# Where VectorE adds the shared convolution products, and when it combines weight signs

## The edit

For a shared group, VectorE now adds the shared product from its PSUM bank to `xb` itself, and then the group's own bank; the bank is free again after the second of these additions. ScalarE's copies, GpSimd's additions and the buffers `part` are gone. In shared tiles VectorE takes the statistics of tile i+1 behind groups 0, 1 and 2 and no longer behind 2, 3 and 4, and SyncE issues the transpose of tile i+1 at group 5 and no longer at group 6. Of the 32 combinations, 24 are made where all were; the other 8 are made one at a time behind heads 17 to 24, in a third set of buffers.

```diff
--- before.py
+++ after.py
@@ -156,12 +156,14 @@
...
     g.tdn = [at(f"tdn{d}", E0 + 1792 * d, [128, 896], BF16) for d in range(3)]
     g.tup = [at(f"tup{d}", E0 + 1792 * (3 + d), [128, 896], BF16) for d in range(3)]
-    g.part = [at(f"part{k}", E0 + 10752 + 2048 * k, [128, 512], F32) for k in range(2)]
     g.pair = [at("pair0", Q, [128, 512], BF16), at("pair1", Q + 1024, [128, 512], BF16),
               at("pair2", E0 + 14848, [128, 512], BF16)]
     g.sgn_lo = [at(f"sgn_lo{k}", R + 49152 + 4096 * k, [128, 2048], FP8) for k in range(2)]
     g.sgn_hi = [at(f"sgn_hi{k}", R + 51200 + 4096 * k, [128, 2048], FP8) for k in range(2)]
     g.cmb = [at(f"cmb{k}", R + 57344 + 4096 * k, [128, 4096], FP8) for k in range(2)]
+    g.sgn_lo += [at("sgn_lo2", 6 * 8192 + 4096, [128, 2048], FP8)]
+    g.sgn_hi += [at("sgn_hi2", 6 * 8192 + 6144, [128, 2048], FP8)]
+    g.cmb += [at("cmb2", 14 * 8192 + 4096, [128, 4096], FP8)]
     g.op = [at(f"op{k}", R + 4096 * k, [128, 4096], FP8) for k in range(RING)]
     home = (1, 1.5, 3, 3.5, 5, 5.5, 7, 7.5, 0, 0.5, 2, 2.5)
     g.comb = [[at(f"comb{p}_{c}", int(8192 * home[3 * p + c]), [128, 2048], BF16) for c in range(3)] for p in range(4)]
@@ -237,7 +239,6 @@
     g.s_td = sem("s_td")
     g.s_pp = sem("s_pp")
     g.s_ps = sem("s_ps")
-    g.s_pc = sem("s_pc")
     g.s_pa = sem("s_pa")
     g.s_b1 = sem("s_b1")
     g.s_lg = sem("s_lg")
@@ -478,6 +479,13 @@
 STEPS = (1, 5, 2, 6, 3, 7, 4)
 
 
+BEFORE = 24
+
+
+def comb_buf(n):
+    return n % 2 if n < BEFORE else 2
+
+
 def step_count(og, st, p):
 
     return 320 + 28 * og + 4 * st + p + 1
@@ -571,7 +579,7 @@
                 load_bias(0)
             if i >= 1 and og == 1:
                 transpose_x(ln2_event(i - 1), g.act[i - 1])
-            if 1 <= i < 15 and og == 6:
+            if 1 <= i < 15 and og == (5 if i in SHARED else 6):
                 e.wait_ge(g.s_cv, 8 * i)
                 transpose_x(ln1_event(i + 1), g.lnT[(i + 1) % 2])
             e.wait_ge(g.s_ce, 8 * i + og + 1)
@@ -616,7 +624,7 @@
 
     def store_combination(n):
         e.wait_ge(g.s_cd, n + 1)
-        e.dma_start(out=g.w_cmb.ap()[n // 4, n % 4], in_=g.cmb[n % 2][:]).then_inc(g.s_cs[n % 2], 16)
+        e.dma_start(out=g.w_cmb.ap()[n // 4, n % 4], in_=g.cmb[comb_buf(n)][:]).then_inc(g.s_cs[n % 2], 16)
 
     e.wait_ge(g.s_ep, 128)
     e.wait_ge(g.s_lq, 32)
@@ -625,11 +633,14 @@
         e.wait_ge(g.s_sd[k], 16 * first_uses(k))
     for n in range(32):
         og, gr = divmod(n, 4)
-        if n >= 2:
-            e.wait_ge(g.s_cd, n - 1)
-        e.dma_start(out=g.sgn_lo[n % 2][:], in_=g.w_sgn.ap()[og, gr]).then_inc(g.s_cl[n % 2], 16)
-        e.dma_start(out=g.sgn_hi[n % 2][:], in_=g.w_sgn.ap()[og, gr + 4]).then_inc(g.s_cl[n % 2], 16)
-        if n >= 1:
+        if n == BEFORE:
+            store_combination(n - 1)
+            e.wait_ge(g.s_aa, 32)
+        elif n >= 2:
+            e.wait_ge(g.s_cd, n if n > BEFORE else n - 1)
+        e.dma_start(out=g.sgn_lo[comb_buf(n)][:], in_=g.w_sgn.ap()[og, gr]).then_inc(g.s_cl[n % 2], 16)
+        e.dma_start(out=g.sgn_hi[comb_buf(n)][:], in_=g.w_sgn.ap()[og, gr + 4]).then_inc(g.s_cl[n % 2], 16)
+        if n >= 1 and n != BEFORE:
             store_combination(n - 1)
     store_combination(31)
     e.wait_ge(g.s_fin, 64)
@@ -755,13 +766,6 @@
             if b % 2 == 0:
                 e.wait_ge(g.s_tr[b // 2], 16 * (ln1_event(i) + 1))
             e.tensor_add(g.pair[b][:], t[:, 1024 * b:1024 * b + 512], t[:, 1024 * b + 512:1024 * b + 1024]).then_inc(g.s_pp, 1)
-        for a in range(1, 4):
-            n = shared_count(i, a)
-            e.wait_ge(g.s_pc, n)
-            e.wait_ge(g.s_xs, 2 * i + a // 2 + 1)
-            for og in (2 * a, 2 * a + 1):
-                x = g.xb[xbuf(i)][:, og * 512:(og + 1) * 512]
-                e.tensor_add(x, x, g.part[n % 2][:]).then_inc(g.s_pa, 1)
 
     for m in range(128):
         og, gr = divmod(m % 64, 8)
@@ -964,16 +968,7 @@
 
     def ln2(i):
         rstd(g.s_var2, i + 1, 8 * i, g.lnst)
-        if i + 1 in SHARED:
-            part_copy(i + 1, 1)
         normalise_x(i, 8 * i, g.lnst, ln2_event(i))
-
-    def part_copy(i, a):
-        n = shared_count(i, a)
-        e.wait_ge(g.s_ps, n)
-        if n > 2:
-            e.wait_ge(g.s_pa, 2 * (n - 2))
-        e.copy(g.part[n % 2][:], PB[conv_bank(i, "sum", a)][:]).then_inc(g.s_pc, 1)
 
     def route_exp(kk):
         e.wait_ge(g.s_nm, kk + 1)
@@ -998,11 +993,7 @@
     scale_x(1)
     for i in range(1, 15):
         ln2(i - 1)
-        if i in SHARED:
-            part_copy(i, 2)
         ln1(i + 1)
-        if i in SHARED:
-            part_copy(i, 3)
         route_exp(i - 1)
         scale_x(i + 1)
         route_copy(i - 1, i - 1)
@@ -1366,6 +1357,8 @@
         e.wait_ge(g.s_cv, n)
         e.wait_ge(g.s_xs, 2 * i + og // 4 + 1)
         if i in SHARED and og >= 2:
+            e.wait_ge(g.s_ps, shared_count(i, og // 2))
+            e.tensor_add(x, x, PB[conv_bank(i, "sum", og // 2)][:]).then_inc(g.s_pa, 1)
             e.wait_ge(g.s_pa, 6 * (i - 1) + og - 1)
         e.tensor_add(x, x, PB[conv_bank(i, "out", og)][:]).then_inc(g.s_ce, 1)
         e.wait_ge(g.s_ce, n)
@@ -1396,7 +1389,7 @@
     for i in range(NI):
         for og in range(NOG):
             conv_epilogue(i, og)
-            s = og - (2 if i in SHARED else 3)
+            s = og - (0 if i in SHARED else 3)
             if 0 <= s <= 2 and 1 <= i < 15:
                 x_stats(i + 1, (0, 2, 5)[s], (2, 5, 8)[s])
             if 1 <= i < 15 and og == 5:
@@ -1501,28 +1494,36 @@
         cols = slice(2048 * h, 2048 * (h + 1))
         e.tensor_sub(g.act[14][:, cols], g.act[15][:, cols], g.act[14][:, cols]).then_inc(g.s_df, 1)
 
-    for n in range(32):
-        k = n % 2
+    def combine_signs(n):
+        k = comb_buf(n)
         lo = g.sgn_lo[k].ap().rearrange("p (a f) -> p a f", a=4)
         hi = g.sgn_hi[k].ap().rearrange("p (a f) -> p a f", a=4)
         b11, b12, b21, b22 = lo[:, :, 0:256], lo[:, :, 256:512], hi[:, :, 0:256], hi[:, :, 256:512]
         t = [g.cmb[k].ap()[:, 1024 * c:1024 * (c + 1)].rearrange("p (a f) -> p a f", a=4) for c in range(4)]
-        e.wait_ge(g.s_cl[k], 32 * (n // 2 + 1))
-        if n >= 2:
-            e.wait_ge(g.s_cs[k], 16 * (n // 2))
+        e.wait_ge(g.s_cl[n % 2], 32 * (n // 2 + 1))
+        if n > BEFORE:
+            e.wait_ge(g.s_cs[(n - 1) % 2], 16 * ((n + 1) // 2))
+        elif n >= 2:
+            e.wait_ge(g.s_cs[n % 2], 16 * (n // 2))
         step(e.tensor_sub(t[0], b12, b11, saturate=False))
         step(e.tensor_sub(t[1], b22, t[0], saturate=False))
         step(e.tensor_sub(t[2], b22, b12, saturate=False))
         e.tensor_sub(t[3], b21, t[1], saturate=False).then_inc(g.s_cd, 1)
-    e.wait_ge(g.s_cd, 32)
-    e.wait_ge(g.s_cs[0], 256)
-    e.wait_ge(g.s_cs[1], 256)
+
+    for n in range(BEFORE):
+        combine_signs(n)
+    for k in range(2):
+        e.wait_ge(g.s_cs[k], 16 * (BEFORE // 2))
 
     e.wait_ge(g.s_ke, 32)
     e.wait_ge(g.s_tp, 4 * 16)
     n_fin = Tally()
 
     def finish_head(kv, col):
+        if col == 12:
+            e.wait_ge(g.s_cd, 32)
+            e.wait_ge(g.s_cs[0], 256)
+            e.wait_ge(g.s_cs[1], 256)
         for hp in range(2):
             e.wait_ge(g.s_sig, n_fin.n + 1)
             step(e.tensor_mul(g.sig[hp][:], g.sig[hp][:], g.dvT[kv][:, hp * 512:(hp + 1) * 512]))
@@ -1553,6 +1554,8 @@
                         e.wait_ge(g.s_sc, 2 * (k - 1) + hp + 1)
                     e.tensor_mul(g.prod[hp][:], bank[:], g.dkT[kv][:, half]).then_inc(g.s_pr, 1)
                     n_qe.up()
+            if 1 <= h - 16 <= 32 - BEFORE:
+                combine_signs(BEFORE + h - 17)
     finish_head(7, 31)
 
     def proj_epilogue(M, og, b, i):
@@ -1787,7 +1790,7 @@
             if kind0 == "out":
                 e.wait_ge(g.s_ce, 8 * i0 + k0 + 1)
             else:
-                e.wait_ge(g.s_pc, shared_count(i0, k0))
+                e.wait_ge(g.s_pa, 2 * shared_count(i0, k0))
 
     for i in range(NI):
         for og in range(NOG):
```

## The computation

```python
x = x + s4_conv(layernorm(x))        # y = conv(u, K)[..., :L] + D * u, along the last axis (4096)
x = x + ffn(layernorm(x))            # routed scales, sign(weight) matmul, bias
x = x + attention(layernorm(x))      # qkv projection, batch 1: sequence over the first axis (2)
x = x + ffn(layernorm(x))            # the same weights again

# ffn: out = (xf * in_scale) @ sign(weight).T * out_scale + bias
# attention over two positions: heads of 128, 32 query heads, 8 key/value heads
```

## Baseline

| | |
|---|---|
| time, median of 3 runs | 3856.39 us |
| the profiled execution's own time | 3848.3 us |
| its span, slowest core | 3846.7 us |
| spans of the 8 cores | 3814.7 to 3846.7 us |
| TensorE busy (matmul) | 3703.1 us, 96% |
| VectorE busy | 1734.7 us, 45% |
| ScalarE busy | 801.9 us, 21% |
| GpSimd busy | 719.4 us, 19% |
| convolution stage, 95 to 480 us: TensorE waits for the transposed tile `lnT` | 15.3 us in 8 waits |

### One profiled run, no edit

One profiled execution on the slowest core, in us unless ns is written; L12 is line 12 of the kernel. 1 busy time (PEld: TensorE's weight loads), 2 busy tenths in 40 slices (PEclk: granted clock), 3 DMA queues, 4 the chain that ended last, 5 costly groups with the idle time before them and its releaser, 6 DMA issues.

```text
span 3846.7 us, 60762 instructions; the slowest of 8 cores (3814.7 to 3846.7 us)
## 1 busy us (share of the span) xinstructions
PE 3703.1 (96%) x21464; PEld 1888.5 (49%) x21464; DVE 1734.7 (45%) x2830; ACT 801.9 (21%) x1100; POOL 719.4 (19%) x887
## 2 busy tenths in 40 slices
PE   6999999999999998997999999999989999999998
PEld 3444444444444444443444444444444444468887
DVE  4777743433443454664222222232255344455555
ACT  4565444333111114000000000000033111111111
POOL 3333102211101100000000015443510010111110
PEclk9999999999999999998999999999999999999999
DMA  5898879878555457895444456786774544445552
GB/s 153 211 240 214 218 159 201 190 187 197 164 158 160 146 159 200 212 215 125 73 77 72 77 101 158 181 197 168 174 233 146 174 146 149 147 140 177 182 176 91
DMA packets 383431, 629.70 MB, mean 164 GB/s; under 512 B 163650, under 2 KB 165122, under 8 KB 381090
## 3 DMA queue, kind: packets, MB, share of 16 engines
q1 hardware_dynamic: 285074, 347.71, 29.7%
q0 software_dynamic: 63760, 211.01, 27.8%
q10 hardware_dynamic: 34304, 67.12, 5.4%
HBM read 551.44 MB, written 167.78 MB: 187 GB/s over the span
## 4 chain that ended last, share of the span: by engine, by line
PE 76%; DMA 9%; DVE 8%; issue 3%; ACT 2%; POOL 1%; SPq 0%; DVEq 0%; ACTq 0%; POOLq 0%
PE PB L1857 32%; PE PB L1931 14%; PE PB L2056 10%; PE PB L2152 8%; DMA sgn_hi<-w_sgn 3%; PE PB L1817 3%; PE PB L2075 3%; DMA lnT<-lnb 2%; DMA rch<-r_scr 2%; PE PB L1871 1%; DMA rq<-r_scr 1%; DVE st L1300 1%; PE PB L1763 1%; ACT lnb L946 1%; POOL wtmp L823 1%
## 5 line engine op out<-in xcount | busy, mean ns | idle before, releaser
L1857 PE MATMUL PB<-sgn,act 128*128 128x512 fp8e4 x4096 | 912.5, 380 | 2.1 <-DVE act L1393 1.1
L1931 PE MATMUL PB<-act,wa 128*128 128x512 bf16 x3584 | 785.5, 381 | 1.1 <-DVE rch L1434 1.1
L1857 PEld LDWEIGHTS PB<-sgn,act 128*128 128x128 bf16 x4096 | 389.4, 98 | 464.1 <-issue 13.6
L1931 PEld LDWEIGHTS PB<-act,wa 128*128 128x128 bf16 x3584 | 352.0, 98 | 427.0 <-issue 9.3
L1857 PE MATMUL PB<-half,act 128*128 128x512 fp8e4 x2048 | 453.2, 380 | 0.0
L2056 PE MATMUL PB<-ring,act 128*128 128x512 bf16 x2048 | 449.6, 379 | 0.1
L2056 PEld LDWEIGHTS PB<-ring,act 128*128 128x128 bf16 x2048 | 198.0, 98 | 233.9 <-issue 0.6
L1857 PEld LDWEIGHTS PB<-half,act 128*128 128x128 bf16 x2048 | 197.3, 98 | 234.1 <-issue 6.5
L1427 DVE TENSOR_TENSOR PB<-PB,osc 128x512 f32<-128x512 f32 x192 | 133.4, 695 | 367.5 <-PE PB L1857 367.5
L1017 ACT CAST osc<-PB 128x512 bf16<-128x512 f32 x186 | 97.0, 594 | 767.6 <-PE PB L1779 767.6
L1817 PE MATMUL PB<-ttoep,lnT 128*128 128x512 bf16 (+3 forms) x1152 | 231.9, 351 | 18.1 <-DMA lnT<-lnb 15.3
(11 more groups left out here) (182 smaller groups left out, 3354.5 us busy)
## 6 DMA issues: line engine op xcount, KB each, us to landing
rch<-r_scr SPq DMA_DIRECT2D x352, 256.0 KB, 4.7
r_scr<-rch SPq DMA_DIRECT2D x256, 256.0 KB, 4.6
wa<-wqkv_pk POOLq DMA_DIRECT2D x112, 512.0 KB, 5.2
xb<-x_in SPq DMA_DIRECT2D x16, 2048.0 KB, 11.0
r_scr<-xb SPq DMA_DIRECT2D x128, 256.0 KB, 3.2
ring<-wffn_pk POOLq DMA_DIRECT2D x64, 512.0 KB, 13.7
rh<-r_scr ACTq DMA_DIRECT2D x32, 1024.0 KB, 5.9
rq<-r_scr ACTq DMA_DIRECT2D x64, 512.0 KB, 5.7
```

Of the source, the lines that this page charges most:

```text
L1857: mm = e.matmul(PB[b][:], z[:, c * 128:(c + 1) * 128], w[:, cc * 512:(cc + 1) * 512], start=(c == 0), stop=(c == CH - 1))
L1931: mm = e.matmul(PB[a_order(h, hp) % 6][:], g.wa[a_slot(n)][:, cc * 128:(cc + 1) * 128], mov, start=(c == 0), stop=(c == CH - 1))
```

## On the chip

The edit cost 0.87% of the run time.

The changed kernel is slower. It took 3886.3 and 3889.2 us, the kernel before 3851.5 to 3856.4 us: a ratio of 1.0087, with a 95% interval of 1.0063 to 1.0111. The profiled execution took 3889.2 us, and its slowest core has a span of 3887.3 us.

The account below looks back on a forecast made before the run. The prediction took the convolution stage as bound by the balance of TensorE and VectorE, and the attention projections as held up by TensorE's wait for VectorE. Sum: 3856.4 - 23.9 + 3 = 3836 us, range 3814 to 3860.

Parts of the forecast that it names:

- The combinations: Attention projections: moving eight combinations between later heads removes TensorE's whole wait, 21.2 us, plus 2.7 us of lower clock: 23.9 us.
- The convolution stage: 12 shared tiles: VectorE's wait for GpSimd is traded for work of the same length, +3 us in all.
- VectorE's waits for GpSimd: Convolution stage: 32.4 of VectorE's 36.7 us idle; the change removes this wait and adds six additions a tile, 4.1 us.
- The earlier transpose: Convolution stage: with the earlier statistics it only shortens a chain that VectorE then fills; no separate size given.
- The clock: Attention projections: 48 matmuls took 12.70 us at granted clock 0.67, against 10.00 us at 1.00: 2.7 us more.
- The other side: Convolution stage: all 72 VectorE additions lengthen it by 56 us, giving 3888 us; named the strongest way to be slower.

## Looking back

### Why the prediction was wrong

The main cause of the slower kernel is VectorE's 72 additions of shared products in the convolution stage. With ScalarE's copies and GpSimd's additions put back and all else of the change kept, the last matmul of the convolution moved from 574.2 to 514.5 us (medians of 8 cores) and the kernel from 1.0087 to 0.9928 of the time before. With the copy kept and VectorE adding it, that matmul was at 550.0 us. So of the 59.7 us, 35.5 us came with the additions themselves and 24.2 us with the PSUM bank that VectorE then frees instead of ScalarE. This split is that of the early order of the statistics, and the two parts are not independent: with the late order and an earlier release the additions cost 18 us.

**The combinations, forecast at -23.9 us: the mechanism was right, the size was not shown.** The prediction took TensorE's wait of 21.2 us for VectorE in the attention projections and 2.7 us of lower clock. Moving the eight combinations alone gave a ratio of 0.9935, about 25 us, and left 1.1 us of that wait. But 21.2 us was the wait of one core; the other seven had 10.7 to 15.8 us, and at the median core the projections became 17.6 us shorter. The median of the eight spans fell by 25.9 us in that run, and 6.8 us of it lie in the stages ahead, whose code is the same. So the closeness of 25 to 23.9 may be luck.

**The convolution stage, forecast at +3 us: the step that failed.** It came out at +55.3 us. The prediction balanced means over a tile: VectorE would have 27.2 to 27.8 us of work and TensorE 27.3 us in a period of 28.1 us, so both fit, and VectorE's waits for GpSimd would be traded for work of the same length. The size of the work was about right: VectorE was busy 80% of the stretch from 200 to 400 us (160.66 us), which is 26.7 us in a period of 33.2 us. TensorE was busy 86% of it (171.88 us). Two things were wrong.

First, it took VectorE's waits for GpSimd (32.4 of 36.7 us idle) as time that the change would hand back. With ScalarE's copies and GpSimd's additions kept and only the statistics and the transpose moved forward, those waits were 3.7 us over the stage, against 53.8 us with nothing changed in it, and the last convolution matmul was at 514.5 us in both. They were slack of an engine that was not the one to end the tile; VectorE waited for TensorE instead.

Second, it left out at which points of a tile TensorE needs VectorE. There are two kinds. Five PSUM banks go round, and group 5 takes the bank of the first shared product. ScalarE's copy used to free it; now VectorE's addition for group 3 does, behind eight statistics of the next tile. TensorE waited there 46.0 us in 12 tiles, and freeing the bank one group sooner, with the same work, removed these waits and brought the last convolution matmul from 574.2 to 535.3 us. The banks for the scales of tile i-2 are the second kind: they wait for VectorE's multiplications, and with the copy kept and VectorE adding it, TensorE waited 23.4 us there. VectorE's work is not spread evenly over the tile, so a mean of 97% to 99% says nothing about its lateness at these points.

**The earlier transpose.** The prediction held that it shortens a chain. With ScalarE's copies and GpSimd's additions kept, TensorE waited for the transposed tile 10.8 to 20.6 us on the eight cores with the early order and 5.6 to 12.4 us with the late one; on each core the total became longer.

**The clock, left out.** The prediction used the granted clock for the attention and not for the convolution. The wait of 3.65 us at 300 us was followed by matmuls at a granted clock of 0.50, and 8 of them took 3.57 us that took 1.89 us later in the same tile. This cost 2.4 us of a turn that was 5.1 us longer than before; in the turn ahead of it, it cost 1.5 us. From 202 to 306 us the granted clock fell from 1.00 to 0.90.

**The other side, 3888 us.** The prediction named as the strongest way to be slower that all 72 additions lengthen the stage, 56 us. It left this outside its range, which ended at 3860 us. The time, 3886 to 3889 us, agrees, but only part of the mechanism does: the additions with the bank freed by the copy cost 35.5 us, and the rest was the bank. That 35.5 + 24.2 us comes near 56 us is luck.

### What to carry to other kernels

Idle time of an engine is not room for work as it stands: it can be slack that the next wait takes up, and work put there can make the engine late for another. Before work is moved there, ask at which instructions the busiest engine waits for that engine, and what will stand ahead of each of them. A copy out of PSUM on a third engine can look like waste and still pay, as the 24.2 us here show, because it separates the release of the bank from the queue of the engine that uses the data. A wait repeated in every tile costs its length and the lower clock behind it, here 3.65 us and 2.4 us in the turn shown.

### What the hardware showed that was not expected

A very small VectorE instruction became slow now and then. The instruction that normalises the router (128x32 elements) took 241 to 243 ns in each of its 14 executions of that stage in the kernel before. In the kernel after (min, median, max ns):

```profile
L1379 DVE TENSOR_SCALAR rout<-rexp x13: 241/634/1222, 120.4 to 508.4; 128x32 bf16<-128x32 f32 x13
```

The timeline of the kernel after has it beside GpSimd's additions of pairs:

```profile
315.17 3.37 POOL L768 TENSOR_TENSOR pair<-lnT 128x512 bf16<-128x512 bf16 x3 [28.26 <-DMA lnT<-lnb]
...
316.32 0.15 DVE L1378 RECIPROCAL rexp<-rexp 128x1 f32<-128x1 f32 x1
316.58 0.88 DVE L1379 TENSOR_SCALAR rout<-rexp 128x32 bf16<-128x32 f32 x1
```

The Trainium skill, "SBUF — State Buffer", section "Who interferes with whom", says that VectorE in a two-port mode, which `tensor_scalar` can take, and GpSimd lock each other out of a shared pair of ports for a whole instruction, and that a VectorE instruction with two SBUF inputs contends with GpSimd's reads. The times agree with it. Nine of the 13 ran beside a GpSimd addition and took 0.33 to 1.22 us, and each ended 0.03 to 0.04 us after an addition of GpSimd had ended; the other four met none and took 0.24 us. The excess stays under the 1.15 us of one GpSimd addition. In the kernel before, those between 200 and 300 us (204.91, 232.11, 259.36 and 286.39 us) fell in pauses of GpSimd, and each took 0.24 us. In the kernel with the copy kept, where VectorE adds from SBUF, two of the 72 additions took 1446 and some 1400 ns at a median of 686 ns, at 208.67 and 364.70 us, both beside GpSimd's additions of pairs (208.42 to 212.24 and 363.30 to 367.12 us):

```profile
L1376 DVE TENSOR_TENSOR xb<-xb,part x72: 672/686/1446, 99.5 to 457.0; 128x512 f32<-128x512 f32 x72
```

That these two cases are this lock was not tested by a run of its own. TensorE waits for the normalised router: 3.5 us in 7 waits from 95 to 540 us, against 3.6 us in 6 before, so it is no part of the main cause.
